# A four-layer mixture-of-experts kernel: six weight slots in layer 0, with loads four tiles ahead

## The chip, the core and the metric

The kernel runs on one core of one Trainium2 chip. The metric is the device time of one execution in microseconds (us). The core has five engines that each work through an instruction list of their own, strictly in order: PE (TensorE, matrix products; PEld are its weight loads), DVE (VectorE), ACT (ScalarE), POOL (GpSimd) and SP (SyncE). In this kernel SP issues the plain DMAs and POOL issues the indirect ones, which gather or scatter rows by a list of indices. Engines wait for one another, and for DMAs, through semaphores.

## The reference, cut to what matters

Sixteen sequences of 256 tokens with 128 features go through four layers. Each layer is `x = x + s * g`, where `s` is a mixing block over the normed input (sine attention, clustered attention, a scan, causal attention) and `g` a gate made from a feed-forward block on the same normed input. In layers 0, 1 and 3 the feed-forward block is a mixture of eight experts.

```python
xn = _layernorm(x)                       # for each of the four layers
s = _L0_attn_ref(xn, ...)                # layer 0: sin(30 q.k) as weights
g = _silu(_L0_ffn_ref(xn, ...))          # top 2 of 8 experts
x = x + s * g

# _L0_ffn_ref, one expert: 128 -> 256 (twice) -> 128, no biases
gating = x @ kernel_gating[e];  up = x @ kernel_up[e]
down = (silu(gating) * up) @ kernel_down[e]
# layers 1 and 3, one expert: 128 -> 512 -> 128, with biases
y = relu(x @ W1[e] + b1[e]) @ W2[e] + b2[e]
```

An expert of layer 0 has 768 numbers in each of 128 partitions (two times 256 and 256), one of layers 1 and 3 has 1156 (512, 512, 4 and 128).

## The kernel before

**Groups and halves.** The 16 sequences form 8 groups of two; the attention of a layer runs group by group. The experts work on halves of 4 groups. When the router's choices of a half are known (`rk` on PE, then `rk` and `sort` on DVE), the rows of the half are put in the order of their experts: `disp` on POOL scatters them to memory (line 755; 16 or 32 indirect DMAs). The sorted rows are cut into tiles of 128 rows, each with one expert. Layer 0 has 39 tiles in each half, 78 in all.

**One tile.** `wl` on POOL (line 766) fetches the weights of the tile's expert into a slot of `wbuf`. Its index list says which expert, so it can only start after `sort`. `xl` on SP (line 724) loads the sorted rows of four tiles to `xsb`, and `tt` on PE (line 995) turns them. `fu` on PE (line 1004) makes the first products and waits for the weights. ACT takes silu (line 1141), DVE multiplies the two parts (line 1462), `fd` on PE (line 1013) makes the second product, and DVE copies it to `yo` (line 1472). That copy tells that the slot is free. `ys` on SP stores four tiles' results. When a half is done, `gy` on POOL (line 785) gathers each group's result rows, 8 indirect DMAs for a group of layer 0. DVE combines them (`cmb`, line 1483), ACT takes the gate and DVE adds to `x` (`res`, line 1494). The next layer's norm (`ln1` on DVE, then line 748 and 750 on POOL; `ln2` on DVE, line 1249) and its router follow.

**The order of the work.** `plan()` gives each piece of work a time in steps, from formulas and tables written by hand, and each engine runs its pieces in the order of these times. In `experts()` a tile's `fu` is followed by the `fd` of the tile two before it (`SECOND_LAG` is 2). `wbuf` has `NW` = 4 slots in all layers, so a load of tile j reuses the slot of tile j - 4. Two loads (`NW - SECOND_LAG`) stand at the beginning of a half, 0.2 steps before its first `fu`; after that the load of tile j + 2 stands at the `fu` of tile j, right behind the `fd` of tile j - 2, and waits for that tile's copy to `yo`. Since POOL works in order, a load also waits for every scatter, gather and norm step that stands before it on POOL.

```python
            out += [(begin, ("wl", l, h, k)) for k in range(NW - SECOND_LAG)]
...
            if j + NW - SECOND_LAG < n:
                out.append((t, ("wl", l, h, j + NW - SECOND_LAG)))
```

The attention of layer 0 (groups 2 to 6 of it while the experts run) stands between the tiles on PE: `sin` scores (line 864), rounding and sine on ACT (lines 1092 and 1097), a subtraction on DVE (line 1500), and the product with the values (line 925).

Of the kernel before, what the change touches and what calls it, by code (L numbers as in the profile page):

```python
# [11 lines left out]
ALU = mybir.AluOpType  # L12
# [3 lines left out]
P = 128  # L16
# [36 lines left out]
FULL = [TOP[l] * HT + NE - 1 if TOP[l] else 0 for l in range(4)]  # L53
NW = 4
HB = 3
# [150 lines left out]


def experts():

# [16 lines left out]
    for at, (kind, l, h, j) in firsts:  # L226
        t = max(at, t + UP_GAP)
        while open_ and (len(open_) >= SECOND_LAG or open_[0][0] + 4 * UP_GAP < t):
            second(min(t, open_[0][0] + 4 * UP_GAP) if open_[0][0] + 4 * UP_GAP < t else t)
        n, q = (FULL[l], j // QUAD) if kind == "fu" else (0, 0)  # L230
        if kind == "fu" and j == 0:
            begin = max([t - AHEAD] + [at for at, x in out if x[0] == "wl"])
            out += [(max([t - 0.06] + [at for at, x in out if x[0] == "xl"]), ("xl", l, h, 0))]
            out += [(begin, ("wl", l, h, k)) for k in range(NW - SECOND_LAG)]
            out += [(t - 0.02, ("tt", l, h, 0)), (t - 0.02, ("xl", l, h, 1))]
        out.append((t, (kind, l, h, j)))
        if kind == "fu":
            if j + NW - SECOND_LAG < n:
                out.append((t, ("wl", l, h, j + NW - SECOND_LAG)))
            if j % QUAD == 2 and QUAD * (q + 1) < n:  # L240
                out.append((t + SECOND_GAP, ("tt", l, h, q + 1)))
                if QUAD * (q + 2) < n:
                    out.append((t + SECOND_GAP, ("xl", l, h, q + 2)))
        open_.append((t, (kind, l, h, j)))
# [91 lines left out]
SORTED = numbers(("sort",))  # L336
TILE_W = numbers(("wl",))
QUAD_X = numbers(("xl",))
# [109 lines left out]
def program(nc, t, out):  # L448

    ctx = ExitStack()  # L450
    with ctx:
# [91 lines left out]

        wbuf = sb("wbuf", [P, NW, R1])
        xsb = sb("xsb", [P, QUAD, D])
# [68 lines left out]
        scattered = [[sem(f"rows_scattered{h}_{n}") for n in range(HALF)] for h in range(2)]  # L614
        w_in = [sem(f"expert_weights{n}_loaded") for n in range(NW)]
        x_in = sem("sorted_rows_loaded")
        y_out = [sem(f"sorted_results{n}_stored") for n in range(2)]
# [27 lines left out]
        def quad_slot(table, item):  # L645

            return (table[item] - 1) % 2, (table[item] - 1) // 2 + 1

        def tokens_T(l, g):
# [88 lines left out]
        def _(pool):  # L738
# [3 lines left out]
            for item in order("POOL"):  # L742
# [15 lines left out]
                elif kind == "wl":  # L758
                    slot, use = (TILE_W[item] - 1) % NW, (TILE_W[item] - 1) // NW + 1
                    pool.wait_ge(sorted_, SORTED["sort", l, h, 0])  # L760

                    if use > 1:
                        pool.wait_ge(*used_at(before["fd", slot]))
                    before["fd", slot] = ("fd", l, h, i)
                    n = R0 if l == 0 else R1
                    nc.gpsimd.indirect_dma_start(  # L766
                        wbuf[:, slot, 0:n], None, t[f"we{l}"],
                        bass.IndirectOffsetOnAxis(ap=widx[:, h, i:i + 1], axis=0)).then_inc(w_in[slot], 16)
                elif kind == "gy" and TOP[l]:
# [20 lines left out]
        def _(pe):  # L790
# [9 lines left out]
            for item in order("PE"):  # L800
# [195 lines left out]
                elif kind == "fu":  # L996
                    q = i // QUAD
                    s_, _ = quad_slot(QUAD_X, ("xl", l, g, q))
                    if i % QUAD == 0:
                        pe.wait_ge(*used_at(("tt", l, g, q)))  # L1000
                    n = TILE_W["wl", l, g, i] - 1
                    pe.wait_ge(w_in[n % NW], 16 * (n // NW + 1))
                    for c in range(4):
                        last = mm(buf[:, 0, c * P:(c + 1) * P], wbuf[:, n % NW, c * P:(c + 1) * P],  # L1004
                                  xsT[:, s_, (i % QUAD) * P:(i % QUAD + 1) * P], start=True, stop=True)
                    last.then_inc(f_ready, 1)
                elif kind == "fd":
                    up = ("fu", l, g, i)
                    pe.wait_ge(*used_at(up))
                    n = (TILE_W["wl", l, g, i] - 1) % NW  # L1010
                    chunks, o = (F0 // P, 2 * F0) if l == 0 else (F1 // P, F1)
                    for c in range(chunks):
                        last = mm(buf[:, 0, 0:D], hT[:, hidden(up), c * P:(c + 1) * P], wbuf[:, n, o + c * D:o + (c + 1) * D],  # L1013
                                  start=c == 0, stop=c == chunks - 1)
                    last.then_inc(d_ready, 1)
# [4 lines left out]
        def _(act):  # L1020
# [18 lines left out]
            for item in order("ACT"):  # L1039
# [94 lines left out]
                elif kind == "fu":  # L1134
# [7 lines left out]
                    else:  # L1142
                        n = (TILE_W["wl", l, g, i] - 1) % NW

                        act.wait_ge(d_ready, SECOND[SECOND_BEFORE[item]])
                        for c in range(F1 // P):
                            ins = go(hT[:, hidden(item), c * P:(c + 1) * P], bank[:, c * P:(c + 1) * P], ACT.Relu,  # L1147
                                     bias=wbuf[:, n, WB1 + c:WB1 + c + 1])
                            if c < F1 // P - 1:
# [15 lines left out]
        def _(dve):  # L1165
# [47 lines left out]
            for item in order("DVE"):  # L1213
# [251 lines left out]
                elif kind == "fd":  # L1465
# [7 lines left out]
                    else:  # L1473
                        n = (TILE_W["wl", l, g, i] - 1) % NW
                        ins = v.tensor_tensor(dst, buf[:, 0, 0:D], wbuf[:, n, WB2:WB2 + D], ALU.add)  # L1475
                    me.tell(ins, *used_at(item))
# [246 lines left out]
```

## Time and profile before

| | |
|---|---|
| runs of the kernel | 1857.97, 1870.62 and 1871.39 us, median 1870.62 |
| profiled execution, own time | 1857.15 us |
| its span, first to last instruction | 1855.4 us |
| PE busy | 1562.1 us, 84% |
| DVE busy | 1100.2 us, 59% |
| ACT busy | 901.3 us, 49% |
| POOL busy | 545.6 us, 29% |
| mean granted clock of PE | 0.894 |
| chain that ended last | PE 50%, DVE 23%, issue 9%, POOL 7%, DMA 5%, ACT 4% |
| weight loads on that chain | 3% |

Times in the rows below count from the span's start. Layer 0's experts run from about 174 us (first `fu`) to 541 us (last copy to `yo`); layer 1's begin at 560 us. A row of the timeline gives start, duration, engine, line and tiles, and in brackets how long the engine had been idle and what released it. A row of the chain gives start, duration and what the chain goes through. A row of the waits gives who waited for whom, the total, how often, and the longest.

### The profile page before, as it was taken

To read this page: it belongs to the slowest core of one execution; us is meant where nothing else is said; L and a number is where in the kernel's file an instruction comes from. 1 tells how busy PE (TensorE), PEld (TensorE's weight loads), DVE (VectorE), ACT (ScalarE), POOL (GpSimd) and SP (SyncE) were. 2 spreads that over 40 slices of the span, in tenths; PEclk is the share of its full clock that TensorE was granted. 3 is DMA by queue.
4 is the path that set the end of the run, shared out by engine and by line. 5 is a ranking of instruction groups with operands and counts; after the bars stand their busy time and mean duration, and the time that the engine had idled before them with its cause. 6 is when DMAs were issued, how large, how long until landed. Compare 5 with 4: busy or idle time off the path is not lost.

```text
span 1855.4 us, 35270 instructions
## 1 busy us (share of the span) xinstructions
PE 1562.1 (84%) x13500; PEld 1145.6 (62%) x13500; DVE 1100.2 (59%) x2653; ACT 901.3 (49%) x1435; POOL 545.6 (29%) x592
## 2 busy tenths in 40 slices
PE   3666878674857789899999998899999978999977
PEld 2444666553745667566776665567777755777744
DVE  4776764465766567748383757655464754454444
ACT  3774655453556654354444343345444433555533
POOL 0035256334252241042020112512121373131133
PEclk9677988887887989899999897999999987999978
DMA  8002444432343322022232000123333323454411
GB/s 234 16 19 78 139 146 139 132 111 80 121 122 114 104 79 78 13 86 72 80 95 64 13 7 17 39 74 101 109 111 120 119 62 93 141 156 143 126 35 41
DMA packets 112805, 168.22 MB, mean 91 GB/s; under 512 B 13824, under 2 KB 85376, under 8 KB 112512
## 3 DMA queue, kind: packets, MB, share of 16 engines
q0 software_dynamic: 34336, 125.07, 21.7%
q1 hardware_dynamic: 78304, 40.90, 7.6%
q8 instruction: 110, 1.80, 0.4%
q14 instruction: 55, 0.45, 0.1%
HBM read 134.47 MB, written 31.46 MB: 89 GB/s over the span
## 4 chain that ended last, share of the span: by engine, by line
PE 50%; DVE 23%; issue 9%; POOL 7%; DMA 5%; ACT 4%; SPq 1%; DVEq 0%; POOLq 0%; ACTq 0%
PE ring L864 10%; PE ring L893 8%; PE ring L1004 7%; PE py L925 6%; PE ring L1013 5%; DMA wbuf<-in_we,widx 3%; DVE probs L1500 3%; POOL sorted_x L755 3%; POOL ybuf L785 3%; PE ring L838 2%; DVE mx L1508 2%; PE ring L839 2%; ACT probs L1092 2%; PE ring L985 2%; PE ring L899 2%
## 5 line engine op out<-in xcount | busy, mean ns | idle before, releaser
L766 POOL DMA_INDIRECT wbuf<-in_we,widx x202 | 195.1, 966 | 612.9 <-DVE yo L1475 418.3
L1104 ACT ACTIVATE probs<-ring 128x1024 f32<-128x1024 f32 (+1 forms) x256 | 234.9, 918 | 274.9 <-PE ring L893 274.6
L1004 PE MATMUL ring<-xsT,wbuf 128*128 128x128 f32 x1616 | 238.5, 295 | 84.6 <-DMA wbuf<-in_we,widx 73.0
L1004 PEld LDWEIGHTS ring<-xsT,wbuf 128*128 128x128 f32 x1616 | 216.5, 207 | 105.5 <-issue 93.2
L893 PE MATMUL ring<-additive 128*128 128x256 bf16 (+2 forms) x1024 | 253.5, 331 | 0.0
L1500 DVE SCALAR_TENSOR_TENSOR probs<-probs,ring 128x1024 f32<-128x1024 f32 x128 | 156.2, 1221 | 113.3 <-ACT probs L1092 111.3
L1147 ACT ACTIVATE hT<-ring,wbuf 128x128 f32<-128x128 f32 x496 | 141.5, 370 | 166.2 <-PE ring L1004 165.9
L864 PE MATMUL ring<-qs,ks 32*128 32x256 f32 (+1 forms) x1536 | 175.1, 313 | 29.7 <-DVE probs L1500 23.3
L785 POOL DMA_INDIRECT ybuf<-sorted_y,pos x160 | 152.8, 955 | 154.9 <-issue 94.3
L1013 PE MATMUL ring<-wbuf,hT 128*128 128x128 f32 x1304 | 194.9, 290 | 2.1 <-DVE hT L1462 1.4
L1013 PEld LDWEIGHTS ring<-wbuf,hT 128*128 128x128 f32 x1304 | 173.7, 201 | 29.2 <-issue 23.9
L925 PE MATMUL py<-probs,vb 128*32 128x128 f32 (+1 forms) x3072 | 186.2, 365 | 0.2 <-ACT probs L1104 0.2
L755 POOL DMA_INDIRECT sorted_x<-xn,pos x160 | 157.8, 986 | 85.6 <-issue 46.1
L864 PEld LDWEIGHTS ring<-qs,ks 32*128 32x128 f32 x1536 | 125.1, 202 | 83.4 <-issue 33.4
L1092 ACT ACTIVATE probs<-ring,rounder 128x1024 f32<-128x1024 f32 x128 | 142.7, 1115 | 41.6 <-PE ring L864 39.8
L1508 DVE TENSOR_REDUCE mx<-ring 128x4 f32<-128x768 f32 x128 | 122.7, 959 | 65.6 <-PE ring L893 62.8
L864 PE MATMUL ring<-ks,qs 32*128 32x128 f32 (+1 forms) x1024 | 135.7, 322 | 18.5 <-DVE mx L1506 18.5
L1097 ACT ACTIVATE probs<-probs 128x1024 f32<-128x1024 f32 x128 | 135.2, 1056 | 4.8 <-DVE probs L1500 4.6
L748 POOL TENSOR_TENSOR veps<-mv,eps 128x4 f32<-128x4 f32 x32 | 6.4, 201 | 441.2 <-DVE mv L1235 441.1
L925 PEld LDWEIGHTS py<-probs,vb 128*32 128x32 f32 x3072 | 90.9, 118 | 68.9 <-issue 34.5
L838 PE MATMUL ring<-hilo,sel 128*128 128x256 f32 x384 | 111.8, 322 | 12.2 <-DVE probs L1500 4.9
L864 PEld LDWEIGHTS ring<-ks,qs 32*128 32x128 f32 x1024 | 90.1, 192 | 45.4 <-DVE mx L1506 20.5
(212 smaller groups left out, 2402.3 us busy)
## 6 DMA issues: line engine op xcount, KB each, us to landing
xsb<-sorted_x SPq DMA_DIRECT2D x52, 256.0 KB
sorted_y<-yo SPq DMA_DIRECT2D x52, 256.0 KB, 2.4
sorted_x<-vcb SPq DMA_DIRECT2D x2, 2560.0 KB, 17.9
wbuf<-in_we,widx POOLq DMA_INDIRECT x202, 4.3
sorted_x<-xn,pos POOLq DMA_INDIRECT x160, 2.2
ybuf<-sorted_y,pos POOLq DMA_INDIRECT x160
out<-x SPq DMA_DIRECT2D x8, 256.0 KB, 2.3
probs<-in_sel SPq DMA_DIRECT2D x1, 1024.0 KB, 5.8
```

The source lines that it names most:

```text
L755: nc.gpsimd.indirect_dma_start(xs_d[h], bass.IndirectOffsetOnAxis(ap=pos[:, h, k, i:i + 1], axis=0), xn[:, i, :], None).then_inc(scattered ...
L766: nc.gpsimd.indirect_dma_start(wbuf[:, slot, 0:n], None, t[f"we{l}"], bass.IndirectOffsetOnAxis(ap=widx[:, h, i:i + 1], axis=0)).then_inc( ...
L785: nc.gpsimd.indirect_dma_start(ybuf[:, k, j, :], None, ys_d[h], bass.IndirectOffsetOnAxis(ap=pos[:, h, k, at:at + 1], axis=0)).then_inc(y_ ...
L864: return mm(buf[:, hh, o:o + mn], w[rows, h // 4, of:of + P], m[rows, h // 4, at:at + mn], start=start, stop=True, skip_group_check=True)
L893: last = mm(dst, identb[:, :], mask, start=False, stop=True, skip_group_check=True)
L925: last = mm(py[ROWS * r:ROWS * (r + 1), o + q0:o + q0 + n], values[:, 4 * quad + r, :], probs[:, slots[r // 2], r % 2, p0:p0 + n], start=q ...
L1004: last = mm(buf[:, 0, c * P:(c + 1) * P], wbuf[:, n % NW, c * P:(c + 1) * P], xsT[:, s_, (i % QUAD) * P:(i % QUAD + 1) * P], start=True, s ...
L1013: last = mm(buf[:, 0, 0:D], hT[:, hidden(up), c * P:(c + 1) * P], wbuf[:, n, o + c * D:o + (c + 1) * D], start=c == 0, stop=c == chunks - 1)
L1092: me.tell(go(probs[:, (TILE_P[item] - 1) % NB], buf[:, :, :], ACT.Identity, bias=rounder[:, :]), turned, SIN[item])
L1104: release(go(probs[:, (TILE_P[item] - 1) % NB, :, 0:w], buf[:, :, 0:w], ACT.Exp, scale=SM))
L1500: release(v.scalar_tensor_tensor(tile, tile, ROUND, buf[:, :, :], ALU.subtract, ALU.subtract))
L1508: release(v.tensor_reduce(mx[:, QT * b:QT * b + QT, h:h + 2].rearrange("p t h -> p h t"), buf[:, :, 0:QT * (NC + P)].rearrange("p h (t k) ...
```

## The change

`wbuf` becomes one stretch of memory of the same size (4 x 1156 numbers per partition). In layer 0 it is cut into six slots of 768 (4608 of the 4624), in the other layers into four of 1156. Layer 0 gets semaphores of its own for the slots, and its tiles are numbered apart. `slots_of(l)` replaces `NW` in `experts()`, so four loads stand at the beginning of a half of layer 0, and then the load of tile j + 4 stands where that of tile j + 2 stood. It reuses the slot of tile j - 2. A load waits for the `yo` copies of all earlier tiles whose place it overlaps; that matters where layer 1 takes over from layer 0.

```diff
-NW = 4
+NW, NW0 = 4, 6
+def slots_of(l):
+    return NW0 if l == 0 else NW
...
-            out += [(begin, ("wl", l, h, k)) for k in range(NW - SECOND_LAG)]
+            out += [(begin, ("wl", l, h, k)) for k in range(slots_of(l) - SECOND_LAG)]
...
-            if j + NW - SECOND_LAG < n:
-                out.append((t, ("wl", l, h, j + NW - SECOND_LAG)))
+            if j + slots_of(l) - SECOND_LAG < n:
+                out.append((t, ("wl", l, h, j + slots_of(l) - SECOND_LAG)))
...
-TILE_W = numbers(("wl",))
+TILE_W = {**numbers(("wl",), lambda x: x[1] == 0), **numbers(("wl",), lambda x: x[1] != 0)}
...
-        wbuf = sb("wbuf", [P, NW, R1])
+        wbuf = sb("wbuf", [P, NW * R1])
...
+        w0_in = [sem(f"first_expert_weights{n}_loaded") for n in range(NW0)]
...
+        def weights_of(l, h, j):
+            n = TILE_W["wl", l, h, j] - 1
+            slot, use = n % slots_of(l), n // slots_of(l) + 1
+            return slot * (R0 if l == 0 else R1), (w0_in if l == 0 else w_in)[slot], 16 * use
...
-                    if use > 1:
-                        pool.wait_ge(*used_at(before["fd", slot]))
-                    before["fd", slot] = ("fd", l, h, i)
                     n = R0 if l == 0 else R1
+                    for at in [k for k in before if k[0] == "w" and k[1] < w0 + n and w0 < k[2]]:
+                        pool.wait_ge(*used_at(before.pop(at)))
+                    before["w", w0, w0 + n] = ("fd", l, h, i)
...
-                    pe.wait_ge(w_in[n % NW], 16 * (n // NW + 1))
+                    pe.wait_ge(loaded, value)
```

The other edits only put the new addresses into the instructions that read `wbuf`. The lists of PE, DVE, ACT and SP keep their order. On POOL the order differs at two places, the beginning and the end of layer 0's loads.

The first place is POOL at the end of half 0's scatters in layer 0 (`sorted_x<-xn,pos`), where the first loads of expert weights (`wbuf<-in_we,widx`) stand; before:

```order
L755 DMA sorted_x<-xn,pos 5120x128
L766 DMA wbuf<-in_we,widx 128x768 [waits places_ready] x2
L755 DMA sorted_x<-xn,pos 5120x128 [waits sorted_rows_blank,places_ready]
L755 DMA sorted_x<-xn,pos 5120x128
L748 TENSOR_TENSOR veps<-mv,eps 128x4 [waits moments_ready]
L750 TENSOR_TENSOR rstd<-veps,half 128x4 [waits rstd_ready]
L755 DMA sorted_x<-xn,pos 5120x128 [waits sorted_rows_blank,places_ready]
L755 DMA sorted_x<-xn,pos 5120x128
L766 DMA wbuf<-in_we,widx 128x768 [waits places_ready] x2
```

and the same place now:

```order
L768 DMA sorted_x<-xn,pos 5120x128
L779 DMA wbuf<-in_we,widx 128x768 [waits places_ready] x4
L768 DMA sorted_x<-xn,pos 5120x128 [waits sorted_rows_blank,places_ready]
L768 DMA sorted_x<-xn,pos 5120x128
L761 TENSOR_TENSOR veps<-mv,eps 128x4 [waits moments_ready]
L763 TENSOR_TENSOR rstd<-veps,half 128x4 [waits rstd_ready]
L768 DMA sorted_x<-xn,pos 5120x128 [waits sorted_rows_blank,places_ready]
L768 DMA sorted_x<-xn,pos 5120x128
L779 DMA wbuf<-in_we,widx 128x768 [waits places_ready] x2
```

Two more loads have moved ahead of the last four scatters. From here on every row of POOL is the same in both kernels, with the same wait, until the second place: the n-th of these rows now loads the tile that is two further on.

The second place is POOL where the scatters of layer 1's half 0 begin, at the end of layer 0's loads; before:

```order
L766 DMA wbuf<-in_we,widx 128x768 [waits bank4_used,places_ready]
L766 DMA wbuf<-in_we,widx 128x768 [waits bank6_used,places_ready]
L755 DMA sorted_x<-xn,pos 5120x128 [waits sorted_rows_blank,places_ready]
L766 DMA wbuf<-in_we,widx 128x768 [waits bank4_used,places_ready]
L755 DMA sorted_x<-xn,pos 5120x128 [waits sorted_rows_blank,places_ready] x13
L766 DMA wbuf<-in_we,widx 128x1156 [waits bank0_used,places_ready]
L766 DMA wbuf<-in_we,widx 128x1156 [waits bank6_used,places_ready]
```

and now:

```order
L779 DMA wbuf<-in_we,widx 128x768 [waits bank4_used,places_ready]
L768 DMA sorted_x<-xn,pos 5120x128 [waits sorted_rows_blank,places_ready] x14
L779 DMA wbuf<-in_we,widx 128x1156 [waits bank4_used,bank6_used,places_ready]
L779 DMA wbuf<-in_we,widx 128x1156 [waits bank6_used,bank0_used,places_ready]
```

The last two loads of layer 0 are gone from here, one of them from between the scatters; layer 1's first two loads now wait for two earlier tiles each.

## Rows read from the trace of the kernel before

**Rows 1.** Windows: us, busy by engine (PE to POOL), PEclk, DMA share, GB/s; sum 174.2 to 558

```profile
174.20:257.30 83.10, 70.61 (x581) 55.03 (x582) 63.11 (x183) 51.51 (x71) 21.48 (x23) 0.93 0.41 124
440.00:469.00 29.00, 12.16 (x104) 9.98 (x103) 13.59 (x38) 9.44 (x12) 13.20 (x14) 0.76 0.28 78
...
sum 383.80, PE 278.18 PEld 219.97 DVE 232.89 ACT 204.55 POOL 161.64; mean PE 27.82 PEld 22.00 DVE 23.29 ACT 20.45 POOL 16.16
...
1300.00:1500.00 200.00, 193.16 (x1771) 146.80 (x1764) 113.68 (x311) 97.74 (x204) 56.15 (x61) 1.00 0.36 112
```

**Rows 2.** Waits, 150 to 560: total us, times, longest us

```profile
POOL wbuf L766 <- DVE yo L1472: 154.4, 45, 9.3
ACT hT L1141 <- PE ring L1004: 142.1, 51, 15.5
PE ring L1004 <- DMA wbuf<-in_we,widx: 71.7, 25, 13.9
DVE hT L1462 <- ACT hT L1141: 69.4, 28, 12.9
```

**Rows 3.** Timeline of POOL and PE around the start of layer 0's experts

```profile
166.05 0.96 POOL L755 DMA_INDIRECT sorted_x<-xn,pos  x1 [0.30 <-issue]
172.24 1.09 PE L995 MATMUL ring<-ident,xsb 128*128 128x128 f32 x4 [13.43 <-DMA xsb<-sorted_x]
```

**Rows 4.** Chain that ended last, at DMAs: start us, us, what

```profile
168.45 3.66 DMA xsb<-sorted_x
190.76 3.74 DMA wbuf<-in_we,widx
555.09 2.78 DMA xsb<-sorted_x
```

**Rows 5.** Waits in 174:257, 257:320, 333:381, 381:413, 413:440, 440:468.5, 468.5:545

```profile
PE ring L1004 <- DMA wbuf<-in_we,widx: 11.0, 7, 2.2
PE ring L1004 <- DMA wbuf<-in_we,widx: 11.6, 4, 5.3
PE ring L1004 <- DMA wbuf<-in_we,widx: 12.2, 3, 9.3
PE ring L1004 <- DMA wbuf<-in_we,widx: 4.9, 1, 4.9
PE ring L1004 <- DMA wbuf<-in_we,widx: 10.7, 2, 10.1
PE ring L1004 <- DMA wbuf<-in_we,widx: 13.9, 1, 13.9
PE ring L1004 <- DMA wbuf<-in_we,widx: 7.3, 6, 2.7
```

**Rows 6.** Timeline: scatters of half 1, a load among them, and `fu` of tile 36

```profile
308.92 0.98 POOL L766 DMA_INDIRECT wbuf<-in_we,widx  x1 [0.30 <-issue]
320.52 1.06 PE L1004 MATMUL ring<-xsT,wbuf 128*128 128x128 f32 x8
```

**Rows 7.** Timeline: the load behind the first group's gathers, and `fu` of tile 46

```profile
356.90 0.95 POOL L766 DMA_INDIRECT wbuf<-in_we,widx  x1 [0.30 <-issue]
369.32 1.06 PE L1004 MATMUL ring<-xsT,wbuf 128*128 128x128 f32 x8
```

**Rows 8.** Timeline around the third and the fourth group's gathers

```profile
427.60 0.95 POOL L785 DMA_INDIRECT ybuf<-sorted_y,pos  x1 [0.30 <-DVE yo L1472]
432.65 2.05 PE L1004 MATMUL ring<-xsT,wbuf 128*128 128x128 f32 x8 [10.06 <-DMA wbuf<-in_we,widx]
440.63 1.29 DVE L1483 TENSOR_TENSOR ybuf<-ybuf,share 128x512 f32<-128x512 f32 x2
463.24 1.03 POOL L750 TENSOR_TENSOR rstd<-veps,half 128x4 f32<-128x4 f32 x1
468.80 1.11 DVE L1249 TENSOR_SCALAR xn<-x,mv,rstd 128x128 f32<-128x128 f32 x4
```

**Rows 9.** Timeline: the first `tt` of layer 1

```profile
558.01 1.09 PE L995 MATMUL ring<-ident,xsb 128*128 128x128 f32 x4 [12.18 <-DMA xsb<-sorted_x]
```

More of the change, by code:

```diff
@@ L758, in _ @@
                 elif kind == "wl":
-                    slot, use = (TILE_W[item] - 1) % NW, (TILE_W[item] - 1) // NW + 1
+                    w0, loaded, use = weights_of(l, h, i)
                     pool.wait_ge(sorted_, SORTED["sort", l, h, 0])
-                    if use > 1:
-                        pool.wait_ge(*used_at(before["fd", slot]))
-                    before["fd", slot] = ("fd", l, h, i)
                     n = R0 if l == 0 else R1
+                    for at in [k for k in before if k[0] == "w" and k[1] < w0 + n and w0 < k[2]]:
+                        pool.wait_ge(*used_at(before.pop(at)))
+                    before["w", w0, w0 + n] = ("fd", l, h, i)
                     nc.gpsimd.indirect_dma_start(
-                        wbuf[:, slot, 0:n], None, t[f"we{l}"],
-                        bass.IndirectOffsetOnAxis(ap=widx[:, h, i:i + 1], axis=0)).then_inc(w_in[slot], 16)
+                        wbuf[:, w0:w0 + n], None, t[f"we{l}"],
+                        bass.IndirectOffsetOnAxis(ap=widx[:, h, i:i + 1], axis=0)).then_inc(loaded, 16)
                 elif kind == "gy" and TOP[l]:
@@ L1000, in _ @@
                         pe.wait_ge(*used_at(("tt", l, g, q)))
-                    n = TILE_W["wl", l, g, i] - 1
-                    pe.wait_ge(w_in[n % NW], 16 * (n // NW + 1))
+                    w0, loaded, value = weights_of(l, g, i)
+                    pe.wait_ge(loaded, value)
                     for c in range(4):
-                        last = mm(buf[:, 0, c * P:(c + 1) * P], wbuf[:, n % NW, c * P:(c + 1) * P],
+                        last = mm(buf[:, 0, c * P:(c + 1) * P], wbuf[:, w0 + c * P:w0 + (c + 1) * P],
                                   xsT[:, s_, (i % QUAD) * P:(i % QUAD + 1) * P], start=True, stop=True)
@@ L1009, in _ @@
                     pe.wait_ge(*used_at(up))
-                    n = (TILE_W["wl", l, g, i] - 1) % NW
+                    w0, _, _ = weights_of(l, g, i)
                     chunks, o = (F0 // P, 2 * F0) if l == 0 else (F1 // P, F1)
                     for c in range(chunks):
-                        last = mm(buf[:, 0, 0:D], hT[:, hidden(up), c * P:(c + 1) * P], wbuf[:, n, o + c * D:o + (c + 1) * D],
+                        last = mm(buf[:, 0, 0:D], hT[:, hidden(up), c * P:(c + 1) * P], wbuf[:, w0 + o + c * D:w0 + o + (c + 1) * D],
                                   start=c == 0, stop=c == chunks - 1)
@@ L1142, in _ @@
                     else:
-                        n = (TILE_W["wl", l, g, i] - 1) % NW
+                        w0, _, _ = weights_of(l, g, i)
                         act.wait_ge(d_ready, SECOND[SECOND_BEFORE[item]])
@@ L1147, in _ @@
                             ins = go(hT[:, hidden(item), c * P:(c + 1) * P], bank[:, c * P:(c + 1) * P], ACT.Relu,
-                                     bias=wbuf[:, n, WB1 + c:WB1 + c + 1])
+                                     bias=wbuf[:, w0 + WB1 + c:w0 + WB1 + c + 1])
                             if c < F1 // P - 1:
@@ L1473, in _ @@
                     else:
-                        n = (TILE_W["wl", l, g, i] - 1) % NW
-                        ins = v.tensor_tensor(dst, buf[:, 0, 0:D], wbuf[:, n, WB2:WB2 + D], ALU.add)
+                        w0, _, _ = weights_of(l, g, i)
+                        ins = v.tensor_tensor(dst, buf[:, 0, 0:D], wbuf[:, w0 + WB2:w0 + WB2 + D], ALU.add)
                     me.tell(ins, *used_at(item))
```

## The prediction, made before the changed kernel was run

> **What bounds the kernel now.** I read the windows first. Late in the program PE is busy 193.2 of 200 us at a granted clock of 1.00; in layer 0's expert stretch it is busy 70.6 of 83.1 us, and later only 12.2 of 29 us at 0.76 [rows 1]. So layer 0 is where PE has time to give. The waits say who takes it: between 150 and 560 us PE stood still 71.7 us, in 25 pieces, for the expert weights, ACT 142.1 us for the products that these delay, and POOL 154.4 us for a result copy before it could issue a load [rows 2]. A load takes 3.7 us from issue to landing on the chain [rows 4], and the next one may only go when the tile two before has been copied; so two tiles of PE time must cover the copy, POOL's turn and 3.7 us, and they often don't.
>
> The 25 waits fall into two kinds when they are counted by stretch [rows 5]. Some are 1 to 2 us (174:257: seven, together 11.0, the longest 2.2). A few are long (5.3, 9.3, 4.9, 10.1, 13.9 us): there POOL had something in front of the load, scatters in the second stretch and in the others a group's eight gathers, which take 8 x 1.25 us (0.95 and 0.30 idle each [rows 8]) and so hold a load back by 10 us.
>
> **The change, part by part.** Nothing is computed otherwise, no byte more is moved, and PE, DVE, ACT and SP keep their order. Each POOL row between the two places shown loads the tile two further on, with the old wait. Every load is thus two tiles earlier; I ask for each stretch what comes next once the weights are there. I work it out by positions in the old trace, since a gain before a stretch moves all its engines alike.
>
> *Beginning.* Two loads go ahead of the last four scatters, and PE is idle there for the sorted rows, 13.4 us [rows 3]. Two issues are 2 x 1.3 = 2.6 us (0.98 busy, 0.30 idle [rows 6]). Against it, the row load that now takes 3.66 us beside two weight loads will have none beside it; at layer 1's first tile it took 2.78 [rows 4]. The loss is 1.7 us at least, and 2.6 + 2 x 3.7 = 10 us if the scatters also queue behind the two transfers. I take 2.
>
> In the trace two loads stand ahead of these scatters already, and the row load followed at 168.45, 2.4 us after the last scatter's issue at 166.05 [rows 3, 4], so two loads did not hold it. The Trainium skill speaks against the edit here: by it, descriptors start in order within one queue of one SDMA engine (DMA: Bandwidth & Descriptors, Two DMAs through the same engine are not ordered). By that rule alone the beginning would cost up to 10 us instead of 2, and the sum below would be 38 instead of 46.
>
> *174:257.* 11.0 us of waits. DVE is busy 63.1 of 83.1 us here [rows 1], and the chain goes through these loads only twice, at 190.76 [rows 4] and one like it; elsewhere DVE's routing and sorting would make PE wait instead. Bounds 0 and 11; I take 5.
>
> *257:320, the scatters of half 1.* 11.6 us of waits. POOL issues back to back here, 1.28 us each (0.98 and 0.30 [rows 6]), and does not get faster when PE does. The load at 308.92 will be tile 36's; with 3.7 us it lands at 312.6. `fu` of tile 36 stood at 320.52 [rows 6]. PE can move up by 7.9 us and then meets POOL. I take 8.
>
> *333:381, the first gathers.* 12.2 us, 9.3 of them in one piece. The load at 356.90, behind the gathers, will be tile 46's and lands at 360.6; its `fu` stood at 369.32 [rows 7]: 8.7 us at most. I take 8.5.
>
> *381:413, the second gathers.* 4.9 us, and some clock: after a long wait a tile's `fu` takes 2.05 us, otherwise 1.06 [rows 8, 6], the two levels of 1.2 and 2.4 GHz, for some microseconds. Bounds 3 and 9; I take 7.
>
> *413:440, the third gathers.* 10.7 us. The last gather is issued at 427.60; with 2.4 us, as the scatter above took, it lands at 430.0; DVE combines at 440.63 now [rows 8] and cannot before. So at most 10.6; I take 9.5.
>
> *440:468.5, the fourth gathers.* 13.9 us, but here two tiles are not enough: the norm step on POOL stands behind gathers and a load and ends at 463.24 + 1.03 = 464.3, and DVE's `ln2` needs it, now at 468.80 [rows 8]. I take 4.5, with a **new wait of DVE for POOL's line of `rstd`** and PE behind it.
>
> *468.5:545.* 7.3 us in six waits. At the end PE waits 12.2 us for layer 1's first rows [rows 9], and what PE gains behind the sort of that half is lost in that wait; so not all of it counts, between 0 and 7.3, and I take 4. One load fewer between the scatters lets these rows come 1.3 us earlier besides. Together 5.3.
>
> Sum: -2 + 5 + 8 + 8.5 + 7 + 9.5 + 4.5 + 5.3 = 45.8, say 46 us. Behind layer 0 nothing has changed but the wait of layer 1's first two loads for even earlier tiles, which costs nothing since those tiles are done; what follows starts earlier and takes as long.
>
> The sum is made against the profiled execution, 1857.15 us: 1811. The three runs before lie 0.8, 13.5 and 14.2 us above it; a run of the changed kernel may lie as far above its own best. I forecast 1815, a little above the sum.
>
> A second rule weighs the clock. The Trainium skill (TensorE: Matmul & The Clock Gate, HAM oscillation — how this bites in real kernels) counts half of the time at the low clock as lost. By it the 24% below full clock in 440:469 would be 7 us of that stretch alone, where I count no clock, and the sum 53. The trace agrees on the two levels (2.05 against 1.06 us), but much of that low-clock time is the waiting itself, where there is nothing to speed up.
>
> **Rivals.**
> 1. *POOL stays the bound.* The stalls come back two tiles later, since a POOL block of 10 us is longer than two tiles of full-clock PE work. For it speaks 440:469; against it that I found tile 46's load in time. Then the four gather blocks give half, 15 instead of 29.5, and the scatters 4 instead of 8: 46 - 18.5 = 27.5, so 1830, and up to 1842 with the runs' own spread.
> 2. *All goes.* The 71.7 us vanish and the clock rises with it: 1857 - 72 - 5 = 1780, the 5 for clock. Against it: POOL's block in front of `rstd`.
> 3. *DVE takes the waits.* PE gets its weights and then waits for DVE as long. For it: DVE's 63.1 of 83.1 us. Against it: in the long waits DVE idles behind ACT, and ACT behind PE (69.4 and 142.1 us, in pieces of up to 12.9 and 15.5 [rows 2]). Only the beginning and a few long waits show: 1850 to 1860.
> 4. *Slower, by the clock.* PE works more densely through layer 0 and the chip grants less. From 174.2 to 558 us PE is busy 278 of 384 us [rows 1]; if the granted clock fell there by a quarter, these 278 us would grow by a third, about 90, and a gain of 46 would be a loss of 44: 1901. It decides from a drop by about a seventh on. Against it: at 193 of 200 us busy the clock was 1.00, and it was lowest, 0.76, where PE waits most [rows 1].
> The change does do what it says: the waits on POOL are the same ones, so the loads are two tiles ahead wherever POOL is not held.
>
> **How the numbers follow.** The forecast (gain 30 to 60) gets 0.62, rival 1 0.19, rival 2 0.08, rival 3 0.08, rival 4 0.03. The range takes in the forecast's own bounds (the upper ends come to -1.7 + 11 + 7.9 + 8.7 + 9 + 10.6 + 4.5 + 8.6 = 59; the lower ends, which hardly come together, to about nothing) and rival 1's middle: 1792 to 1841. About 1% is what a measurement of this kernel can tell from no change. Against the median of 1870.62, faster by over 1% is below 1852: the forecast, rivals 1 and 2, and little of rival 3, 0.89. Within 1%: most of rival 3, 0.08. Slower: rival 4, 0.03.
>
> **What would show it.** In the changed profile PE's waits for `wbuf` between 150 and 560 us should be under 15 us instead of 71.7, and these left over should stand behind POOL's gathers or in the scatters of half 1; the first `tt` should come about 2 us later; DVE should wait some microseconds for POOL at `ln2` near the fourth gathers; POOL's wait for DVE's copies should remain large; and the granted clock in layer 0 should rise. Layer 1 should begin at about 560 - 46 = 514 us, and from there to the end take 1295 us as before. I am wrong if the waits for weights go and others of the same size stand in their place on PE, or if the gain made by 560 us is not there at the end.

## The result and the profile after

The changed kernel takes 1827.51 us (median of four runs, 1820.42 to 1829.54), the kernel before in the same comparison 1871.01. The ratio is 0.9767, with a 95% interval of 0.9739 to 0.9795. Its profiled execution takes 1820.42 us with a span of 1818.5, against 1857.15 and 1855.4 before: 36.7 us less. In the code all lines past the new functions stand 13 further down (the load is line 779, `fu` 1017, `fd` 1026, `tt` 1008, the copy to `yo` 1485, `rstd` 763, `ln2` 1262, the sine subtraction 1513).

The waits of the changed kernel between 150 and 560 us, to be held against [rows 2]:

```profile
POOL wbuf L779 <- DVE yo L1485: 105.3, 38, 6.3
ACT hT L1154 <- PE ring L1017: 80.5, 44, 16.5
DVE hT L1475 <- ACT hT L1154: 24.5, 22, 3.8
PE ring L877 <- DVE probs L1513: 22.4, 18, 2.9
PE ring L1017 <- DMA wbuf<-in_we,widx: 16.7, 8, 5.1
PE ring L877 <- DVE yo L1485: 8.0, 1, 8.0
PE ring L1017 <- issue: 5.0, 3, 3.4
PE ring L1017 <- DVE yo L1485: 2.5, 1, 2.5
```

and two rows of before that have no place in [rows 2] but answer to rows here:

```profile
PE ring L864 <- DVE probs L1500: 11.0, 9, 2.9
PE ring L1004 <- issue: 1.6, 2, 0.9
```

PE's waits for weights fell from 71.7 to 16.7 us, by 55. The time fell by 36.7. Some 23 us came back as waits in the new list: 11.4 more for DVE's `probs`, 8.0 in one wait for a copy to `yo`, 3.4 in a wait marked `issue` (tile 39, explained below), 0.5 in the wait at `fu`.

The windows of the changed kernel, two of [rows 1] and the stretch from the first `fu` of layer 0 to the first of layer 1:

```profile
174.20:257.30 83.10, 71.47 (x581) 56.47 (x582) 63.77 (x184) 51.35 (x71) 20.50 (x22) 0.89 0.43 129
440.00:469.00 29.00, 26.15 (x202) 21.99 (x200) 19.93 (x55) 17.85 (x24) 7.69 (x9) 0.84 0.37 112
178.00:523.20 345.20, 272.49 (x2208) 215.46 (x2208) 232.90 (x547) 204.68 (x266) 161.00 (x170) 0.89 0.44 133
```

and that last stretch in the kernel before:

```profile
174.20:559.80 385.60, 279.26 (x2208) 220.67 (x2209) 232.89 (x547) 205.14 (x266) 163.14 (x172) 0.85 0.40 121
```

The same 2208 PE rows lie in 345.2 us instead of 385.6. PE is busy 6.8 us less with them, which I put down to the clock (0.85 to 0.89). The rest is waiting that went.

Where it came, by the start of `fu` of some tiles in the two traces (tile 39 is the first of half 1; the last line is layer 1's first):

| `fu` of tile | before | after | after minus before |
|---|---|---|---|
| 0 | 174.23 | 177.98 | +3.8 |
| 22 | 260.13 | 261.06 | +0.9 |
| 36 | 320.52 | 312.40 | -8.1 |
| 39 | 333.55 | 328.39 | -5.2 |
| 49 | 380.95 | 366.55 | -14.4 |
| 54 | 411.11 | 388.56 | -22.5 |
| 58 | 438.07 | 405.99 | -32.1 |
| 62 | 469.61 | 426.18 | -43.4 |
| 63 | 473.71 | 440.40 | -33.3 |
| 77 | 534.38 | 498.13 | -36.3 |
| layer 1 | 559.83 | 523.25 | -36.6 |

From layer 1's first `fu` to the end it is 1295.3 us, before 1295.5.

Rows of the changed kernel's timeline, from several places: the last scatter of half 0 and the first `tt` (for [rows 3]); a load among the scatters of half 1 and `fu` of tile 36 (for [rows 6]); `fu` of tile 39; the load behind the first gathers and `fu` of tile 46 (for [rows 7]); the fourth gathers, the load behind them, `rstd`, `ln2`, PE's wait (for [rows 8]); layer 1's first `tt` (for [rows 9]):

```profile
169.76 0.96 POOL L768 DMA_INDIRECT sorted_x<-xn,pos  x1 [0.30 <-issue]
176.00 1.09 PE L1008 MATMUL ring<-ident,xsb 128*128 128x128 f32 x4 [15.59 <-DMA xsb<-sorted_x]
...
308.55 0.98 POOL L779 DMA_INDIRECT wbuf<-in_we,widx  x1 [0.30 <-issue]
328.39 1.13 PE L1017 MATMUL ring<-xsT,wbuf 128*128 128x128 f32 x8 [3.41 <-issue]
...
350.80 0.95 POOL L779 DMA_INDIRECT wbuf<-in_we,widx  x1 [0.30 <-issue]
354.80 1.62 PE L1017 MATMUL ring<-xsT,wbuf 128*128 128x128 f32 x6 [5.07 <-DMA wbuf<-in_we,widx]
...
420.98 0.95 POOL L798 DMA_INDIRECT ybuf<-sorted_y,pos  x1 [9.56 <-DVE x L1507]
431.03 0.95 POOL L779 DMA_INDIRECT wbuf<-in_we,widx  x1 [0.31 <-issue]
432.29 1.03 POOL L763 TENSOR_TENSOR rstd<-veps,half 128x4 f32<-128x4 f32 x1
433.42 1.13 DVE L1262 TENSOR_SCALAR xn<-x,mv,rstd 128x128 f32<-128x128 f32 x4 [8.17 <-POOL rstd L763]
435.75 0.80 PE L877 MATMUL ring<-qs,ks 32*128 32x256 f32 x4 [7.97 <-DVE yo L1485]
...
521.43 1.09 PE L1008 MATMUL ring<-ident,xsb 128*128 128x128 f32 x4 [11.93 <-DMA xsb<-sorted_x]
```

The chain that ended last, at its DMAs up to tile 46 (for [rows 4]):

```profile
169.76 2.46 DMA sorted_x<-xn,pos
172.30 3.56 DMA xsb<-sorted_x
280.41 4.73 DMA wbuf<-in_we,widx
308.55 3.71 DMA wbuf<-in_we,widx
320.35 3.43 DMA xsb<-sorted_x
350.80 3.86 DMA wbuf<-in_we,widx
```

Of all the weight loads of layer 0 three are left on it, two among the scatters of half 1 and the one behind the first gathers.

### The profile page after: what moved, and what is told of

Same layout as the page of the kernel before. It is cut to its first block, busy times and chain, and to the rows that moved or that the text cites. A ratio compares the mean times of both kernels' runs of the same rounds, so it can differ in the third digit from the quotient of the medians.

```text
span 1818.5 us, 35186 instructions
## 1 busy us (share of the span) xinstructions
PE 1544.5 (85%) x13418; PEld 1142.7 (63%) x13500; DVE 1100.8 (61%) x2653; ACT 900.8 (50%) x1435; POOL 545.4 (30%) x592
## 4 chain that ended last, share of the span: by engine, by line
PE 50%; DVE 24%; issue 10%; POOL 7%; ACT 4%; DMA 4%; SPq 1%; DVEq 0%; POOLq 0%; ACTq 0%
PE ring L877 10%; PE ring L906 7%; PE ring L1017 7%; PE py L938 6%; PE ring L1026 5%; DVE probs L1513 3%; POOL sorted_x L768 3%; POOL ybuf L798 3%; PE ring L851 2%; DVE mx L1521 2%; ACT probs L1105 2%; DMA wbuf<-in_we,widx 2%; PE ring L852 2%; PE ring L998 2%; PE ring L912 2%
## 5 line engine op out<-in xcount | busy, mean ns | idle before, releaser
L1017 PE MATMUL ring<-xsT,wbuf 128*128 128x128 f32 x1616 | 232.7, 290 | 31.0 <-DMA wbuf<-in_we,widx 18.6
L906 PE MATMUL ring<-additive 128*128 128x256 bf16 (+2 forms) x942 | 233.9, 324 | 13.7 <-issue 13.4
L1017 PEld LDWEIGHTS ring<-xsT,wbuf 128*128 128x128 f32 x1616 | 212.4, 204 | 49.1 <-issue 36.8
L877 PEld LDWEIGHTS ring<-qs,ks 32*128 32x128 f32 x1536 | 123.8, 200 | 101.8 <-DVE probs L1513 42.4
L851 PE MATMUL ring<-hilo,sel 128*128 128x256 f32 x384 | 115.0, 329 | 14.4 <-DVE probs L1513 5.2
```

The source lines that it names most:

```text
L877: return mm(buf[:, hh, o:o + mn], w[rows, h // 4, of:of + P], m[rows, h // 4, at:at + mn], start=start, stop=True, skip_group_check=True)
L906: last = mm(dst, identb[:, :], mask, start=False, stop=True, skip_group_check=True)
L1017: last = mm(buf[:, 0, c * P:(c + 1) * P], wbuf[:, w0 + c * P:w0 + (c + 1) * P], xsT[:, s_, (i % QUAD) * P:(i % QUAD + 1) * P], start=True, ...
```

## The experiments

Eleven runs, each beside runs of the kernel before on the same chip. Places (when a tile's `fu` starts) are compared besides times, since the run's time also holds what layer 1 does (last section). The profiled executions of the changed kernels reach their first `fu` between 175.36 and 181.81 us; some 2.5 us of that are POOL's two issues (below), the rest is there when PE begins to wait for the first rows.

**Five slots, three ahead.**

```diff
-NW, NW0 = 4, 6
+NW, NW0 = 4, 5
```

> Five slots in layer 0 instead of six, loads three tiles ahead instead of four (two before). My theory: each tile of lead takes one tile's time (3 to 5 us) off each of the five long waits for weights, and the short waits go with the first tile already. So about 24 us less than the kernel before, ratio 0.987, and PE's waits for weights in layer 0 at about 30 us (71.7 before, 16.7 with six slots). Rival, that one more slot is enough because only the short waits count: as fast as six slots, 0.977. Rival, that POOL is the bound whatever the lead: under 10 us less, 0.995.

1841.76 us, ratio 0.9867 (0.9842 to 0.9892). PE's waits for weights: 37.5 us, layer 1's first tile 24.4 us earlier than before. The first of the two slots, with its tile of lead, gives two thirds by place (24.4 of 36.6 us) and over half by time.

**Six slots, loads at the old places.**

```diff
-            out += [(begin, ("wl", l, h, k)) for k in range(slots_of(l) - SECOND_LAG)]
+            out += [(begin, ("wl", l, h, k)) for k in range(NW - SECOND_LAG)]
...
-            if j + slots_of(l) - SECOND_LAG < n:
-                out.append((t, ("wl", l, h, j + slots_of(l) - SECOND_LAG)))
+            if j + NW - SECOND_LAG < n:
+                out.append((t, ("wl", l, h, j + NW - SECOND_LAG)))
```

> Six slots in layer 0, but the loads at their old places in POOL's order, two tiles ahead; a load then reuses the slot of the tile four before it and hardly ever waits for a copy. My theory: what counts is the load's place in POOL's order in front of gathers and scatters, so only the short waits go, and the first two gather blocks start some microseconds earlier since POOL no longer waits for copies: about 15 us less than before, 0.992, with PE's waits for weights at about 40 us. Rival, that the slot's wait for the copy is what holds the loads: as fast as the changed kernel, 0.977. Rival: nothing, 1.000.

1851.58 us, 0.9911 (0.9876 to 0.9946); 46.9 us of waits for weights, the longest 14.0; layer 1's first tile 16.9 us earlier. Memory alone lets POOL wait less for copies (78.6 us, before 154.4), so all its work moves up. The first scatter of half 1 in the changed kernel, and that scatter and `fu` of tile 36 in this run:

```profile
256.02 1.02 POOL L768 DMA_INDIRECT sorted_x<-xn,pos  x1 [0.30 <-issue]
...
251.44 0.99 POOL L768 DMA_INDIRECT sorted_x<-xn,pos  x1 [0.30 <-issue]
312.38 1.06 PE L1017 MATMUL ring<-xsT,wbuf 128*128 128x128 f32 x8
```

Up to the first gathers this is worth as much as the lead: tiles 36 and 49 start at 312.38 and 366.59, in the changed kernel at 312.40 and 366.55 (whose first `fu` stood 2.0 us later). From the second gathers on it is not: tile 54 comes 6.4 us later than there, the waits of 10.3 and 14.0 us behind the third and fourth gathers stay, and layer 1's first tile comes 19.7 us later. What only the lead buys is cover for POOL's blocks of gathers.

**Four ahead in half 1 alone.** `lead_of` replaces `slots_of` at the two places of `experts()`.

```diff
+def lead_of(l, h):
+    return (NW0 if (l, h) == (0, 1) else NW) - SECOND_LAG
```

> Six slots, but four tiles ahead in half 1 of layer 0 only; half 0 keeps two tiles. My theory: half 1 has the four gather blocks and holds most of the gain; half 0's gain (short waits and scatters, about 12 us) is mostly given back by the later first rows (2.6 us) and at the change of halves (3 us). So 28 to 31 us less than before, 0.984, with the first rows of layer 0 not later than before. Rival, that both halves share evenly: 18 us less, 0.990.

1824.93 us, 0.9766 (0.9740 to 0.9793): the size was missed, since half 0's lead is worth nothing in sum (half 0 keeps its six slots here). Layer 1's first tile is 38.9 us earlier, with the lead in both halves 36.6; 1.8 of these 2.3 us are the earlier first `fu`. PE waits for the first rows

```profile
174.18 1.09 PE L1013 MATMUL ring<-ident,xsb 128*128 128x128 f32 x4 [12.95 <-DMA xsb<-sorted_x]
```

12.95 us here. In the profiles with two loads ahead of the last scatters this wait was 12.95 to 13.43 us, in the one with three (five slots) 14.29, and in those with four 15.50 to 16.52: POOL's two issues.

**The norm step ahead of the fourth gathers.** POOL issues the fourth group's gathers behind the third group's `rstd` and one more load.

```diff
-OFFSETS = {}
+OFFSETS = {("POOL", "gy", 0, 3, 0): 0.0895}
...
-    return [x for _, x in sorted(((t + OFFSETS.get((engine, x[0]), 0.0), x) for t, x in TIMED), key=lambda p: p[0])]
+    return [x for _, x in sorted(((t + OFFSETS.get((engine,) + x, 0.0), x) for t, x in TIMED), key=lambda p: p[0])]
```

> The changed kernel, with the fourth group's gathers on POOL moved behind the third group's norm step and one more weight load, which stood behind them. My theory: DVE waits there for the norm step's rstd (PE stands 8.0 us behind it), and the gathers wait for the third group's residual anyway, 1.4 us before the norm step can run; so 4 to 7 us less than the changed kernel, ratio to the kernel before 0.973 to 0.975, and PE's wait of 8 us behind the copy to yo near 430 us gone or under 4. Rival, that DVE's backlog or the gathers' landing sets the pace there: no gain over 0.977, the wait only moves to the combination of the fourth group.

1825.74 us, 0.9772 (0.9745 to 0.9799): by the time no gain. By its trace the wait at `ln2` went, and one of two thirds its size came one tile on, where DVE's combine waits for the gathers that are now later and PE for DVE:

```profile
438.29 1.29 DVE L1496 TENSOR_TENSOR ybuf<-ybuf,share 128x512 f32<-128x512 f32 x2 [5.41 <-DMA ybuf<-sorted_y,pos]
440.68 1.87 PE L831 MATMUL ring<-wr,sg 128*128 128x1 f32 x8 [5.21 <-DVE yo L1485]
```

Layer 0 from its first `fu` to layer 1's was 5.1 us shorter than in the changed kernel, but that execution reached its first `fu` 3.8 us later.

The next four ran on one chip, beside eleven runs of the kernel before (median 1868.58).

**The changed kernel again.**

> The changed kernel once more, to stand beside the three others on one chip: 0.977 of the kernel before, its up matmuls at the places of the first profile (tile 78 36 to 37 us earlier than in the kernel before). If the second level of the clock in layer 1 (the stretch of 20 us seen in the four runs ahead of this one) belongs to the execution and not to their edits, its profile may show it too.

1828.84 us, 0.9809 (0.9769 to 0.9849). Every `fu` from tile 22 to layer 1 stands within 0.5 us of the first profile but one (2.4 us, at tile 55), so places in layer 0 can be compared to about half a microsecond, but for what an execution is already late at its first tile. The end does not: its span is 1828.2 us against 1818.5.

**Half 1 alone with the norm step ahead.** The two edits above together.

> Four tiles ahead in half 1 alone, and the fourth gathers of layer 0 on POOL behind the third group's rstd and one more load. Theory (the two parts add, since the one ends at tile 39 and the other begins at tile 57): the start of the experts is 2 us later than before instead of 3.8, tile 78 is some 43 us earlier than in the kernel before (38.9 of the half-1 kernel and the 5 that the other order gave in layer 0), 0.973 to 0.975 of the kernel before. Rival (the other order only moves the wait of DVE to the next gathers): tile 78 at 38 to 40 us, 0.9766 as the half-1 kernel.

1820.42 us, 0.9768 (0.9727 to 0.9809); against the changed kernel's median on the same chip 8.4 us less. Layer 1's first tile is 42.4 us earlier than before: near the theory's 43, though this execution's first tile was 5.2 late.

**Two of the first four loads behind the last scatters.**

```diff
-            out += [(begin, ("wl", l, h, k)) for k in range(slots_of(l) - SECOND_LAG)]
+            out += [(begin + (0.11 if (l, h) == (0, 0) and k > 1 else 0), ("wl", l, h, k)) for k in range(slots_of(l) - SECOND_LAG)]
```

> The changed kernel with two of its first four loads put behind the last scatters of half 0, where the others are ahead of them. Theory (POOL in order delays the last scatters by two issues of 1.28 us, and the rows by as much): the first transpose of rows comes 2 to 2.6 us sooner than in the changed kernel, and no load is late in the first six tiles, since the third and fourth still land before their tiles; of the 2.5 us some is lost up to tile 36, as the half-1 kernel's start was; 0.9755 of the kernel before where it stays, 0.977 where tile 10 has given it back. Rival (the rows are late by DMA engines shared with loads, not by POOL): the first transpose stays at 176.

1829.05 us, 0.9805 (0.9763 to 0.9847): the whole time shows nothing. The wait for the first rows is 13.10 us instead of 15.55, and layer 1's first tile 40.8 us earlier than before instead of 36.4. So it was POOL's order that held the rows, not the transfers. What was gained was lost in layer 1, where this execution takes 1307.7 us from its first `fu` to the end and the others 1295 to 1306.

**Half 1's scatters drawn out.**

```diff
-        placed += spread([("disp", l, h, j) for j in range(HT)], at, at + 0.35 * TOP[l])
+        placed += spread([("disp", l, h, j) for j in range(HT)], at, at + (0.48 if (l, h) == (0, 1) else 0.35) * TOP[l])
```

> The changed kernel with half 1's scatters over 0.96 steps instead of 0.70, one to two loads between two pairs. Theory (PE's waits of 8.3 us at tiles 28 to 36 come from POOL's back-to-back issue, 1.28 us each, three to five between two tiles): these waits fall under 3 us, and tile 36 is 5 us earlier than in the changed kernel; the last scatters end nearer to half 1's first rows, so at tile 39 1 to 3 us are lost again; 0.9745 of the kernel before. Rival (half 1's rows become the bound): the wait at tile 39 grows by 5 us or more, 0.977 to 0.979.

1835.81 us, 0.9842 (0.9797 to 0.9887). Tile 36 starts at 301.40 instead of 312.39, the waits for weights fall to 9.9 us, and all of it is given back before tile 39, which stands at 328.39 as in the changed kernel:

```profile
320.60 0.97 POOL L768 DMA_INDIRECT sorted_x<-xn,pos  x1 [0.30 <-issue]
326.42 1.09 PE L1008 MATMUL ring<-ident,xsb 128*128 128x128 f32 x4 [16.44 <-DMA xsb<-sorted_x]
```

The rival's mechanism was right; the time lies above its range as well. The last scatter moved from 311.12 to 320.60, and half 1's rows behind it: drawing the scatters out only chose who waits for POOL. Layer 1's first tile comes 1.7 us later than in the changed kernel (524.95 against 523.25), so most of the longer time lies behind layer 0 and is not explained by the edit.

**Half 1's scatters three loads sooner.** In the changed kernel POOL works without a pause from 256 to 317 us:

```profile
L768 POOL DMA_INDIRECT sorted_x<-xn,pos x32 | 31.3, 977 | 9.7 <-issue 8.5 <-DVE yo L1485 1.2
L779 POOL DMA_INDIRECT wbuf<-in_we,widx x16 | 15.5, 972 | 4.9 <-issue 4.0 <-DVE yo L1485 0.9
```

48 issues in 61.4 us. The sort that the scatters need ended 12 us before. The Trainium skill (DMA: Bandwidth & Descriptors, Issuing engines are not separate DMA queues) says that the time to initiate a DMA is usually small beside the DMA. Here it is not: 1.28 us each against the 3.71 of a load, and POOL does all of them one after the other.

```diff
-DISPATCH = [(0, 0, 1.55), (0, 1, 3.391), (1, 0, 6.4), (1, 1, 9.6), (3, 0, 13.6), (3, 1, 17.65)]
+DISPATCH = [(0, 0, 1.55), (0, 1, 3.25), (1, 0, 6.4), (1, 1, 9.6), (3, 0, 13.6), (3, 1, 17.65)]
...
-        placed += spread([("disp", l, h, j) for j in range(HT)], at, at + 0.35 * TOP[l])
+        placed += spread([("disp", l, h, j) for j in range(HT)], at, at + (0.42 if (l, h) == (0, 1) else 0.35) * TOP[l])
```

> The changed kernel with half 1's scatters begun three loads sooner (the sort of half 1 ends at 244.0, its first scatter is issued at 256.0) and then two after each load, with the last at the same load as in the changed kernel. Theory (in the changed kernel POOL issues without a pause from 256 to 317, 48 issues of 1.28 us, and is the bound of PE there and of half 1's first rows; between 225 and 255 it idles 3 to 4 us ahead of each load): the scatters end 6 to 9 us sooner, PE's waits for weights at tiles 22 to 36 (8.3 us) fall under 3, and tile 39 comes 5 to 8 us sooner than in the changed kernel (5.2 before the kernel before there, 11 to 13 here); 0.974 to 0.976 of the kernel before where it is kept to the end. Rival (the change of halves is bound by DVE's queue, which stood ahead of tile 39 in the changed kernel): tile 36 comes sooner and tile 39 does not, 0.9767 to 0.98.

1821.87 us, 0.9769 (0.9744 to 0.9794), beside eleven runs before with a median of 1866.6.

```profile
306.39 0.97 POOL L768 DMA_INDIRECT sorted_x<-xn,pos  x1 [0.30 <-issue]
319.10 0.63 PE L1008 MATMUL ring<-ident,xsb 128*128 128x128 f32 x4 [2.86 <-DMA xsb<-sorted_x]
320.81 2.05 PE L1017 MATMUL ring<-xsT,wbuf 128*128 128x128 f32 x8 [0.64 <-issue]
```

The scatters end 4.7 us sooner, not 6 to 9, but tile 39 stands at 320.81, 7.6 us sooner than in the changed kernel, as the theory had it; layer 1's first tile is 42.4 us earlier than before instead of 36.6. The wait for DVE at tile 39 (3.41 us) is gone with it, so DVE's queue was no bound of its own there. The whole time missed the theory's 0.974 to 0.976 by a little, and lies within the interval of the changed kernel.

**The combinations.** Half 1 alone, the norm step ahead and the early scatters:

> Four tiles ahead in half 1 alone, the fourth gathers behind the third group's rstd, and the early scatters. Theory (they add): tile 78 some 48 us sooner than in the kernel before (42.4 without the early scatters, and 5 to 8 of them, less what DVE takes), 0.971 to 0.973. Rival (DVE's queue at the change of halves): 42 us and 0.974 to 0.977, as without the early scatters.

1817.16 us, 0.9738 (0.9713 to 0.9764); layer 1's first tile 49.0 us earlier than before, 6.6 more than without the early scatters. That is the theory's number, but only half is the parts adding up: 3.3 us are this execution's earlier first `fu` (176.13 against 179.40). The early scatters gave the other 3.3, where with the lead in both halves they had shortened the stretch from layer 0's first `fu` to layer 1's by 7.0. With the lead in half 1 alone the first scatter already stood at 246.56 instead of 256.02, which fits that less was left to gain.

Four ahead in both halves, with two of the first loads late, and the other two edits as above:

> Four tiles ahead in both halves with two of the first four loads behind half 0's last scatters, the fourth gathers behind the third group's rstd, and the early scatters. Theory: half 0's lead of four now costs its start nothing and keeps what it gains while the scatters stand between the loads, so tile 78 is 2 to 4 us sooner than with the lead in half 1 alone: some 50 us sooner than in the kernel before, 0.970 to 0.972. Rival (half 0's lead nets to nothing, as the run with it in half 1 alone showed): the same place and time as that run, within 2 us.

1817.05 us, 0.9733 (0.9707 to 0.9758); layer 1's first tile 51.5 us earlier, 2.5 more than in the run before. By place the theory's difference of 2 to 4 us holds, by time the two are equal. Both are some 10 us below the changed kernel's medians (1827.51, 1828.84), which ran beside other runs of the kernel before.

## Why it came out so, step by step

The forecast was 1815 and the median 1827.51, within the range; the sum gave 1811 for the profiled execution, which took 1820.42. The loads were two tiles ahead and PE's waits for weights went, as forecast; the gain was 36.7 us instead of 46. By the sum's own terms, read from the places of `fu` above:

| stretch (before) | term | came |
|---|---|---|
| beginning | -2 | -3.8 |
| 174:257 (to tile 22) | +5 | +2.9 |
| 257:320 (to tile 36) | +8 | +9.0 |
| 320:333 (to tile 39) | none | -2.9 |
| 333:381 (to tile 49) | +8.5 | +9.2 |
| 381:413 (to tile 54) | +7 | +8.1 |
| 413:440 (to tile 58) | +9.5 | +9.6 |
| 440:468.5 (to tile 63) | +4.5 | +1.2 |
| 468.5:545 (to layer 1) | +5.3 | +3.3 |

- **Beginning.** Of the 3.8 us, 2.16 are PE's longer wait (15.59 against 13.43 in [rows 3]); by 1.6 us PE reached that wait later, ahead of every edit, so they belong to the execution. The 2.16 are the two issues. That the row load would be faster with no weight loads beside it failed: it took 3.56 us against 3.66 [rows 4]. The prediction overlooked that two loads still follow the scatters in POOL's new list. The last scatter landed after 2.46 us, so the 10 us by the rule of the Trainium skill (DMA: Bandwidth & Descriptors, Two DMAs through the same engine are not ordered) did not come, and the run with two loads put late shows POOL's order as the cause.
- **174:257** was mis-sized. The 11.0 us of waits for weights went altogether, and PE waited for DVE instead, in the changed kernel from 178 to 261:

```profile
PE ring L877 <- DVE probs L1513: 6.3, 5, 2.6
PE ring L1017 <- DVE work L1451: 1.1, 1, 1.1
```

  Only 2.9 us stayed. And the lead is not what brought them: the two runs that kept half 0 at two tiles ahead (loads at the old places, half 1 alone) have no wait for weights here either, and take 81.6 and 82.6 us from the first `fu` to tile 22 against 83.1 in the changed kernel and 85.9 before. Half 0's slots gave it; half 0's lead cost the beginning.
- **The scatters** came as worked out from POOL's limit. That limit is a place, 312.6: the load at 308.55 is tile 36's and lands at 312.26, and its `fu` starts at 312.40. The 9.0 is 8.1 and the 0.9 by which PE was late at tile 22. So the sum was wrong to add 174:257 to it: what PE gains ahead of a stretch that POOL bounds is lost there. The two runs with half 0 at two tiles ahead are 3.5 and 2.3 us sooner than the changed kernel at tile 22, and within 0.5 us of it at tile 36.
- **The change of halves** had no term, and lost 2.9 us: at tile 39 PE waited 3.41 us, the time of DVE's casts, copies and `probs` ahead of the rows' copy, where it had waited 0.81 for DVE before. The step of the forecast that failed, here and at the scatters, is that each stretch's gain was carried whole into the next.
- **The first three gather blocks** gave 26.9 us for 25. What is left of the first is the wait of 5.07 us behind the load at 350.80.
- **The fourth gathers** were the largest miss. The new wait came where it was forecast, DVE 8.17 us for `rstd` at `ln2`, and `ln2` moved up by 35.4 us, 3.3 more than tile 58. But behind the wait PE ran at its lower level (granted clock 0.50 from 435.7 to 440.4; for the same rows before 1.00, from 471.1 to 473.8). The same rows between it and tile 63, two of them before

```profile
471.14 0.50 PE L864 MATMUL ring<-qs,ks 32*128 32x256 f32 x4
472.22 1.07 PE L925 MATMUL py<-probs,vb 128*32 128x256 f32 x16
```

  and after

```profile
437.62 1.94 PE L938 MATMUL py<-probs,vb 128*32 128x256 f32 x16
440.40 1.91 PE L1017 MATMUL ring<-xsT,wbuf 128*128 128x128 f32 x8
```

  took 4.65 us (from 435.75, the wait's end, to 440.40) instead of 2.57 (471.14 to 473.71). So 3.3 - 2.1 = 1.2 instead of 4.5. I priced the wait and not the clock behind it. The other 1.2 us of the miss is `rstd` itself: it moved up by 31.0 us and not by tile 58's 32.1 (432.29 against 463.24), behind gathers that waited 9.56 us for DVE.
- **The end** gave 3.3 of 5.3. Tile 77 to layer 1's first `fu` is 25.1 us against 25.4: the load that is gone from among the scatters brought 0.3 and not 1.3.
- **The clock.** It rose over layer 0 (0.85 to 0.89), as forecast. The windows of [rows 1] hold other tiles now, so by tiles: from tile 0 to 22 it fell from 0.93 to 0.91, and from tile 58 to 63, with the new wait in it, from 0.81 to 0.75. PE's busy time over layer 0 fell by 6.8 us. The rule of the Trainium skill (TensorE: Matmul & The Clock Gate, HAM oscillation — how this bites in real kernels), half of low-clock time lost, would give an estimate of 20 us from the two rows (15% of 385.6 less 11% of 345.2). The rows show a third of that; the rest of the low clock stood under waits.
- **What it was to show.** Waits for weights 16.7 us (under 15 was expected), behind gathers and among scatters, as said. First `tt` 3.76 later instead of 2. POOL's wait for copies still 105.3 us. Layer 1's first `fu` at 523.25 instead of 514, and the same time as before from there on.
- **The rivals.** POOL did stay the bound in 257:317, as the early and the drawn-out scatters show, but not at the first three gathers, where more than the forecast came. Waits for DVE took back some 23 us of 55, not most, and 8.0 of these were POOL's `rstd` behind DVE.

## What to carry to other kernels

When a prefetch is late because its issuing engine works in order, more buffers help by the copy they no longer wait for, which also starts that engine's next block of issues sooner, and a longer lead helps by the block that it must cover; here the buffers alone gave 16.9 of 36.6 us by place. Then count the issues: where POOL issued everything back to back, drawing its block out only moved the wait, and starting the block earlier is what gained. Do not add a gain to that of a later stretch whose place another engine fixes. Price a new wait at the engine that sets the end, and with the slower clock that it leaves behind.

## What was not expected of the hardware

Two executions of the same kernel stand within a microsecond of each other at nearly every tile up to tile 22 of layer 1 and then part. Around the same wait of PE, in the first profile of the changed kernel

```profile
732.63 0.58 PE L877 MATMUL ring<-qs,kcs 32*128 32x256 f32 x2 [1.16 <-DVE scratch L1548]
...
720.00:740.00 20.00, 17.80 (x160) 11.47 (x162) 17.11 (x45) 6.55 (x8) 0.00 (x0) 0.91 0.00 1
740.00:760.00 20.00, 16.25 (x150) 10.96 (x153) 16.18 (x33) 7.41 (x9) 1.30 (x3) 0.83 0.00 1
```

and in the second (the windows' columns as in [rows 1])

```profile
732.87 0.58 PE L877 MATMUL ring<-qs,kcs 32*128 32x256 f32 x2 [1.16 <-DVE scratch L1548]
...
720.00:740.00 20.00, 18.46 (x153) 11.43 (x152) 17.15 (x44) 5.57 (x7) 0.00 (x0) 0.81 0.00 1
740.00:760.00 20.00, 15.99 (x107) 12.77 (x105) 14.53 (x25) 5.47 (x7) 0.00 (x0) 0.67 0.00 1
```

In the windows around and behind the same 1.16 us of idling the granted clock was 0.91 and 0.83 in one and 0.81 and 0.67 in the other, and tile 23 of layer 1 came 4.7 us later in the second, the tile before it 0.6. From layer 1's first `fu` to the end the profiles took 1295 to 1308 us, with no edit there. Gains of 5 us, plain in layer 0, are lost in that spread; what decides between the two courses was not tried.
